# Masked row extrema written to SBUF, exponentials in place there, mask products dropped, and a new order of two streams

**Profile.** One profiled execution on the slowest core, in us unless ns is written; L12 is line 12 of the kernel. 1 busy time (PEld: TensorE's weight loads), 2 busy tenths in 40 slices (PEclk: granted clock), 3 DMA queues, 4 the chain that ended last, 5 costly groups with the idle time before them and its releaser, 6 DMA issues.

```text
span 765.1 us, 12863 instructions; the slowest of 8 cores (758.7 to 765.1 us)
## 1 busy us (share of the span) xinstructions
PE 615.2 (80%) x4572; PEld 394.1 (52%) x4572; DVE 437.9 (57%) x1300; ACT 413.8 (54%) x1184; POOL 162.2 (21%) x248
## 2 busy tenths in 40 slices
PE   4987888776768989999998888787679678968556
PEld 4444545454236546667555565544544466645444
DVE  2568787874886845545744449665329333662222
ACT  0568776661111378882577656476456666535521
POOL 1000001011002920003810004433206200440000
PEclk9999998996879999999999999989999797898886
DMA  8900000000000000000000000200200200020000
GB/s 233 310 3 1 2 1 2 1 2 0 0 1 1 0 1 2 1 1 1 1 1 1 2 1 1 50 1 1 50 1 1 50 1 1 1 49 1 15 1 14
DMA packets 6204, 15.42 MB, mean 20 GB/s; under 512 B 957, under 2 KB 3389, under 8 KB 5630
## 3 DMA queue, kind: packets, MB, share of 16 engines
q1 hardware_dynamic: 6142, 14.61, 6.7%
HBM read 10.41 MB, written 0.52 MB: 14 GB/s over the span
## 4 chain that ended last, share of the span: by engine, by line
PE 53%; DVE 23%; ACT 14%; issue 6%; DMA 1%; POOL 1%; SPq 1%; POOLq 0%; ACTq 0%; DVEq 0%
PE ps L476 9%; PE ps L634 6%; ACT s_probs L907 5%; PE ps L505 5%; PE ps L489 5%; PE ps L621 5%; DVE s_turn L1269 4%; ACT s_probs L848 4%; DVE ps L1139 3%; PE ps L681 2%; PE ps L644 2%; PE ps L797 2%; DVE s_probs L1182 2%; PE ps L785 2%; ACT s_turn L826 2%
## 5 line engine op out<-in xcount | busy, mean ns | idle before, releaser
L1139 DVE CUSTOM_DVE_ANT_0 ps<-ps,causal 128x384 f32<-128x384 f32 (+3 forms) x256 | 119.0, 520 | 78.4 <-PE ps L476 78.3
L848 ACT ACTIVATE s_probs<-ps,s_nm 128x384 f32<-128x384 f32 (+3 forms) x256 | 134.1, 541 | 37.1 <-DVE s_nm L1139 28.5
L826 ACT COPY s_turn<-ps 128x512 f32<-128x512 f32 (+1 forms) x176 | 90.0, 537 | 62.8 <-PE ps L489 35.7
L476 PE MATMUL ps<-s_k,s_q 64*128 64x512 f32 (+3 forms) x384 | 73.2, 485 | 21.4 <-ACT s_probs L848 19.6
L489 PE MATMUL ps<-ident,s_probs 128*128 128x128 f32 x480 | 75.0, 286 | 8.1 <-ACT s_turn L826 5.2
L489 PEld LDWEIGHTS ps<-ident,s_probs 128*128 128x128 f32 x480 | 52.4, 143 | 40.1 <-issue 33.5
L505 PE MATMUL ps<-s_turn,s_v 128*64 128x128 f32 (+1 forms) x960 | 69.9, 286 | 1.7 <-ACT s_turn L826 1.7
L1026 POOL COPY s_tmp<-s_inv 128x512 f32<-128x512 f32 x32 | 19.7, 615 | 234.6 <-DVE s_inv L1151 165.2
L505 PEld LDWEIGHTS ps<-s_turn,s_v 128*64 128x64 f32 (+1 forms) x960 | 51.4, 131 | 33.7 <-issue 17.7
L907 ACT ACTIVATE s_probs<-ps,s_nm,s_rn 128x128 f32<-128x128 f32 x128 | 57.0, 478 | 10.8 <-DVE s_nm L1236 10.7
L634 PE MATMUL ps<-wqkv,s_hT 128*128 128x512 f32 x96 | 53.9, 669 | 10.1 <-ACT s_hT L975 6.5
(11 more groups left out here) (165 smaller groups left out, 1069.7 us busy)
## 6 DMA issues: line engine op xcount, KB each, us to landing
s_vs<-s_v SPq DMA_DIRECT2D x4, 512.0 KB, 5.6
w1qkv<-in_w1qkv_dram SPq DMA_DIRECT2D x1, 1536.0 KB, 10.0
wqkv<-in_wqkv_dram SPq DMA_DIRECT2D x1, 1536.0 KB, 14.6
s_vs<-s_v SPq DMA_DIRECT2D x4, 384.0 KB, 3.8
s_vs<-in_wmod_dram SPq DMA_DIRECT2D x2, 384.0 KB, 4.9
w<-in_w_dram SPq DMA_DIRECT2D x1, 768.0 KB, 6.7
gw<-in_gw_dram SPq DMA_DIRECT2D x1, 682.0 KB, 18.1
s_x<-in_x_dram SPq DMA_DIRECT2D x2, 256.0 KB, 7.5
```

What stands on the lines that cost most here:

```text
L476: ins = pe.matmul(st.bank(e)[:, at:at + n], q[rows_, qt * P:(qt + 1) * P], st.k[rows_, k, 0:n], start=True, stop=True)
L826: act.copy(st.turn[:, (2 * i + e) % TURN_SLOTS, 0:n], turns_in.bank(st, "p", r, i, e)[:, 0:n]).then_inc(turns_in.emptied(st, "p", r, i, e), 1)
L848: ins = act.activation(st.probs[:, slot % PROB_SLOTS, at:at + n], st.bank(e)[:, at:at + n], ACT.Exp, bias=st.nm[:, col:col + 1], scale=-1. ...
L1139: ins = dve.tensor_tensor_reduce(out=part, in0=part, in1=causal[:, N - n:], op0=ALU.add, op1=ALU.min, scale=1.0, scalar=BIG, accum_out=st. ...
```

**Starting point.**

| what | before |
|---|---|
| median of 3 runs, us | 769.75 (769.22 to 795.93) |
| profiled execution, us | 766.85 |
| its span on the slowest core, us | 765.1 |
| mean granted TensorE clock of that core | 0.915 |
| TensorE busy, us (share of the span) | 615.2 (80%) |
| VectorE busy, us | 437.9 (57%) |
| ScalarE busy, us | 413.8 (54%) |
| GpSimd busy, us | 162.2 (21%) |

**Computes.**

```python
# differential attention (scores of two halves, one softmax minus lam times the other)
A1 = jnp.where(causal, einsum(Q1, K1) * scaling, neg_inf); A2 = ...
attn = softmax(A1) - lam * softmax(A2)
# feed-forward with a pick: 8 blocks of 64 columns
quant_mask = jnp.argmax(mask_logits, axis=-1)
relu = jax.nn.relu(einsum(xf, w1p[j, quant_mask]))
# causal attention of 16 heads
weights = softmax(jnp.where(mask, scores, NEG_INF))
# local attention
mask = (i < j) | (i > j + WINDOW) | (j == -1)
attn = softmax(jnp.where(mask, sim, -finfo.max))
```

**Patch.**

- The masked minimum of a head is written by VectorE to the SBUF buffer of the probabilities; ScalarE takes the exponentials there in place. The next scores wait for VectorE's step. The buffer has 8 slots instead of 6, and its wait moves from ScalarE to VectorE.
- In the local attention the mask products are gone; VectorE adds the band and takes the maximum in four pieces of 128 columns per head instead of one reduction.
- In the feed-forward with the pick, the four tiles are staggered with two buffers each, and one product of each tile moves from VectorE to GpSimd.
- The weights of the local layers are loaded only after the feed-forward, into memory that the early weights used; one zero fill and one wait for it go, and a value load becomes smaller.
- ORDER has new tables on all engines. A copy routine for VectorE is added that nothing calls.

```diff
-PROB_SLOTS, TURN_SLOTS = 6, 4
+PROB_SLOTS, TURN_SLOTS = 8, 4
...
 ORDER = {
...
-        (1, 1), (0, 2), (1, 1), (0, 7), (1, 2), (0, 1), (1, 1), (0, 1), (1, 1), (0, 1), (1, 1), (0, 1), (1, 3), (0, 1), (1, 4), (0, 1), (1, 1), (0, 1), (1,
+        (1, 1), (0, 13), (1, 1), (0, 1), (1, 2), (0, 1), (1, 2), (0, 1), (1, 2), (0, 1), (1, 1), (0, 3), (1, 2), (0, 3), (1, 2), (0, 2), (1, 1), (0, 3), (1,
...
         def pe_scores(pe, st, A, r, i, s):
-                pe.wait_ge(st.exped.sem, st.exped.at(2 * cell, r))
+                pe.wait_ge(st.maxed.sem, st.maxed.at(2 * cell, r))
...
         def pe_local(pe, st, r):
-                        pe.wait_ge(st.exped.sem, st.exped.at(2 * i, r))
-                    for p in range(2):
+                        pe.wait_ge(st.maxed.sem, st.maxed.at(3 * i - 1, r))
+                    for g in range(2 * NT):
+                        k0 = max(HALF * (g - 1), 0)
                         for e in range(2):
                             half = slice(HALF * e, HALF * e + HALF)
-                            pe.matmul(st.bank(e)[HALF * p:HALF * p + HALF, :], identb[half, half], bands[half, P * p:P * p + N], start=True, stop=False)
...
         def act_exp(act, st, A, r, i, s, e):
-                ins = act.activation(st.probs[:, slot % PROB_SLOTS, at:at + n], st.bank(e)[:, at:at + n], ACT.Exp, bias=st.nm[:, col:col + 1], scale=-1.0,
+                part = st.probs[:, slot, at:at + n]
+                ins = act.activation(part, part, ACT.Exp, bias=st.nm[:, col:col + 1], scale=-1.0,
...
         def dve_max(dve, st, A, r, i, s, e):
+            slot = 2 * cell + e
+            if slot >= PROB_SLOTS:
+                if s:
+                    dve.wait_ge(st.joined.sem, st.joined.at(i - 1))
+                else:
+                    turns_in.wait_full(dve, st, "p", r, (slot - PROB_SLOTS) // (2 * A.parts), e)
...
-                part = st.bank(e)[:, at:at + n]
-                ins = dve.tensor_tensor_reduce(out=part, in0=part, in1=causal[:, N - n:], op0=ALU.add, op1=ALU.min, scale=1.0, scalar=BIG, accum_out=st.nm[:, col:col + 1])
+                ins = dve.tensor_tensor_reduce(out=st.probs[:, slot % PROB_SLOTS, at:at + n], in0=st.bank(e)[:, at:at + n], in1=causal[:, N - n:], op0=ALU.add, op1=ALU.min, scale=1.0, scalar=BIG, accum_out=st.nm[:, col:col + 1])
...
         def dve_local(dve, st, r):
-                        ins = dve.tensor_reduce(st.peak[:, 4 * e:4 * e + 4], st.bank(e).rearrange("p (t n) -> p t n", n=P), AX.X, ALU.max, negate=True)
+                        for t in range(NT):
+                            ins = dve.tensor_tensor_reduce(out=st.probs[:, slot % PROB_SLOTS, t * P:(t + 1) * P], in0=st.bank(e)[:, t * P:(t + 1) * P],
+                                                           in1=bands[:, min(t, 1) * P:min(t, 1) * P + P], op0=ALU.add, op1=ALU.max, scale=1.0, scalar=-BIG,
+                                                           accum_out=st.peak[:, 4 * e + t:4 * e + t + 1])
...
         def pool_stream(pool, st):
+            for t in range(NT):
+                pool.wait_ge(st.f_eq.sem, st.f_eq.at(t + 1))
+                pool.tensor_tensor(blocks(st.eq[t % 2]), blocks(st.eq[t % 2]), rev.unsqueeze(1).to_broadcast([P, FB, FX]), ALU.mult).then_inc(st.f_cand.sem, 1)
...
         def dve_stream(dve, st):
-            for t in range(NT):
+            for t in range(NT + 2):
+                if t >= 2:
+                    dve.wait_ge(st.f_mask.sem, st.f_mask.at(t - 1))
...
-                dve.tensor_tensor(blocks(st.eq), blocks(st.eq), rev.unsqueeze(1).to_broadcast([P, FB, FX]), ALU.mult).then_inc(st.f_cand.sem, 1)
```

More of the change, by code:

```diff
@@ L81, in host_tables @@
     band = np.where((c[None, :] >= a[:, None]) & (c[None, :] <= a[:, None] + WIN), 0.0, NEG).astype(f)
-    first = np.where(c[None, :] < HALF, NEG, band).astype(f)
+    first = np.where(c[None, :] <= a[:, None], 0.0, NEG).astype(f)
     quarters = (i[:, None] // 32 == np.arange(4)[None, :]).astype(f)
@@ L87, in host_tables @@
         "rope": rope, "xpos": xpos, "ident": np.eye(P, dtype=f),
-        "causal": causal, "bands": np.concatenate([first] + [band] * NT, 1), "quarters": quarters,
+        "causal": causal, "bands": np.concatenate([np.where(i[:, None] < HALF, first, band), band], 1), "quarters": quarters,
         "shift": np.concatenate([down, carry], 1), "rev": (FX - np.arange(FX)).astype(f)[None, :],
@@ L258, in adaln_kernel @@
         turns_in = Turns(ctx, nc, [ps[:, 6 + n, :] for n in range(2)])
-        ident, identb, shift = sb("ident", [P, P]), sb("identb", [P, P], BF16), sb("shift", [P, 2 * P])
+        ident, shift = sb("ident", [P, P]), sb("shift", [P, 2 * P])
         down, carry = shift[:, 0:P], shift[:, P:2 * P]
         causal = sb("causal", [P, N])
-        bands = sb("bands", [P, N + P], BF16)
+        bands = sb("bands", [P, 2 * P])
         cols = sb("cols", [P, a["cols"].shape[1]])
@@ L273, in adaln_kernel @@
         ones = sb("ones", [1, P])
-        w0 = sb("w0", [P, 6 * 256])
         wo0 = sb("wo0", [P, 2, D])
         lamd, neglam = sb("lamd", [P, 2, H0]), sb("neglam", [P, H0])
-        m1, m2 = sb("m1", [P, FL]), sb("m2", [FL + 1, FB * FX])
-        fw1, fw2 = sb("fw1", [P, FB * FX]), sb("fw2", [P, 4, D])
+        early = sb("early", [P, FL + 3 * FB * FX])
+        m1, m2 = early[:, 0:FL], early[0:FL + 1, FL:FL + FB * FX]
+        fw1 = early[:, FL + FB * FX:FL + 2 * FB * FX]
+        fw2 = early[:, FL + 2 * FB * FX:].rearrange("p (j n) -> p j n", n=D)
         cT, cE = sb("cT", [P, 2, B]), sb("cE", [P, 2, B])
@@ L281, in adaln_kernel @@
         w1qkv, w1out = sb("w1qkv", [P, 3 * H1 * DH1]), sb("w1out", [P, 8, D])
-        rope, xpos = sb("rope", [P, 2, NT, DH1]), sb("xpos", [P, 4, NT, DHW])
+        rope = sb("rope", [P, 2, NT, DH1])
+        xpos = early[:, 0:4 * NT * DHW].rearrange("p (w t d) -> p w t d", w=4, t=NT)
         turns = sb("turns", [P, DEPTH, 4, NT, DHW])
         wqkv, wow = sb("wqkv", [P, DEPTH, 3 * INNER]), sb("wow", [P, DEPTH, 4, D])
+        w0 = wqkv[:, 0, :]
         gw1, gw2 = sb("gw1", [P, DEPTH, 2 * HID]), sb("gw2", [P, DEPTH, NC, D])
@@ L309, in __init__ @@
                 self.ssn, self.rn, self.nw = (sb(n(w), [P, 64]) for w in ("ssn", "rn", "nw"))
-                self.mx = sb(n("mx"), [P, 2, FB])
+                self.mx = sb(n("mx"), [P, 4, FB])
                 self.prods = [self.turn[:, 2 * i:2 * i + 2, :] for i in range(2)]
@@ L317, in __init__ @@
                 self.lrT = self.k[0:FL + 1, 0, :]
-                self.eq, self.mask, self.hid0 = (self.probs[:, i, :] for i in range(3))
+                self.eq, self.hid0 = ([self.probs[:, 2 * n + t, :] for t in range(2)] for n in range(2))
                 self.aT = self.q
@@ L342, in __init__ @@
                 self.normed = signal(n("normed"), 4, 4)
-                self.vs_zero = signal(n("vs_zero"), 1, 1)
                 self.vs_moved = signal(n("vs_moved"), 32, 32)
                 self.scores = signal(n("scores"), 4 * CELLS, 2 * CELLS, 2 * CELLS, 2 * PAIRS, 2 * PAIRS)
-                self.maxed = signal(n("maxed"), 4 * CELLS, 2 * CELLS, 2 * CELLS, PAIRS, PAIRS)
+                self.maxed = signal(n("maxed"), 4 * CELLS, 2 * CELLS, 2 * CELLS, 3 * PAIRS, 3 * PAIRS)
                 self.exped = signal(n("exped"), 4 * CELLS, 2 * CELLS, 2 * CELLS, 2 * PAIRS, 2 * PAIRS)
@@ L352, in __init__ @@
                 self.inverse = signal(n("inverse"), 0, PAIRS, PAIRS, PAIRS, PAIRS)
-                self.peaked = signal(n("peaked"), PAIRS, PAIRS)
                 self.fold = signal(n("fold"), CELLS)
@@ L399, in adaln_kernel @@
         wmod = [wmods[:, 6 * D * l:6 * D * (l + 1)] for l in range(2)]
-        bandf = late.k[:, 2:4, :].rearrange("p t n -> p (t n)")[:, 0:N + P]
         lam = late.k[:, 0:1, :].rearrange("p o (n f) -> p (o n) f", n=4)
@@ L407, in adaln_kernel @@
             "layer0": [(w0[:, :], a["w0"]), (causal[:, :], a["causal"]), (lam, a["lam"].partition_broadcast(P))],
-            "masks": [(bandf, a["bands"]), (rows[:, :], a["rows"].partition_broadcast(P)), (wo0[:, :, :], a["wo0"])],
+            "masks": [(bands[:, :], a["bands"]), (rows[:, :], a["rows"].partition_broadcast(P)), (wo0[:, :, :], a["wo0"])],
             "ffn0": [(m1[:, :], a["m1"]), (m2[:, :], a["m2"]), (fw1[:, :], a["fw1"]), (fw2[:, :, :], a["fw2"])],
@@ L414, in adaln_kernel @@
         loaded = {part: ctx.enter_context(nc.semaphore("loaded_" + part)) for part in loads}
-        s_const, s_silu, s_modc, s_mod, s_gate, s_lam, s_masks, s_wo0, s_turns = (ctx.enter_context(nc.semaphore("s_" + w)) for w in (
-            "const", "silu", "modc", "mod", "gate", "lam", "masks", "wo0", "turns"))
+        s_const, s_silu, s_modc, s_mod, s_gate, s_lam, s_wo0, s_turns = (ctx.enter_context(nc.semaphore("s_" + w)) for w in (
+            "const", "silu", "modc", "mod", "gate", "lam", "wo0", "turns"))
         CONSTS = 6 + B
@@ L436, in _ @@
             sp.dma_start(streams[1].x[:, :, :], x_dram[1]).then_inc(streams[1].x_loaded.sem, 16)
```

(183 more changed lines are left out.)

**After the run.** New time over old: 0.9477, so faster.

| what | before | after |
|---|---|---|
| median of 3 runs, us | 769.75 | 729.1 (729.09 to 729.49) |
| ratio of after to before (95% interval) | | 0.9477 (0.9449 to 0.9504) |
| span of the profiled core, us | 765.1 | 727.3 |
| TensorE busy, us | 615.2 | 602.0 |
| TensorE idle in the span (span less busy), us | 149.9 | 125.3 |

The change makes the kernel 5.2% faster. Of the 37.8 us by which the span shrinks, 24.6 are idle time of TensorE that is gone and 13.2 are time in which it was busy.

The account below looks back on a forecast made before the run. It took TensorE, busy 615 of 765 us, as the largest part of the chain of waits, and the pick as bound by VectorE. Sum: 22 + 5 + 9 - 10 = 26 us less, 744 us, range 718 to 770.

Parts of the forecast that it names:

- Order as a mere risk: New static order fits badly, in-order engines wait on the wrong stream: about 785 us; slower by over 2% given 0.12.
- The release: Before scores and local mask products: VectorE frees banks earlier, most of 41 us idle can go; 22 us counted.
- TensorE's own work: Local attention: the dropped mask products are 7.5 us of TensorE; 5 us of gain counted.
- The local maxima on VectorE: Local attention: 128 pieces, 58 us of VectorE instead of 20.5, mostly hidden by slower ScalarE; 10 us loss counted.
- The pick: VectorE-bound pick: 5.5 us of products move to GpSimd, 9.2 us wait for logits mostly goes; 9 us counted.
- The exponentials: ScalarE's exponentials keep their 541 ns when they read SBUF.

Follow-up runs that it names:

- the changed code with the streams together: Kernel after with only ORDER changed: ready step first, streams kept together up to the pick; 723.27 us, about 0.940 of the kernel before.

**Why the prediction was right, and where its sizes were off.**

The forecast was 744 us with a range of 718 to 770, faster; measured were 729.1 us against 769.75. The direction was right, and so was the main term, score banks that VectorE frees earlier; the gain was 40.6 us where 26 were counted. The sum left out the order and the clock, so that it came this near is in part luck.

**The main cause: score banks that are free before the exponentials, together with an order that uses them.** In the kernel before, TensorE stood 47.2 us before the first matmuls of a cell (scores, or mask products in the local layers) and waited for ScalarE's exponentials; after, 12.7 us of waits for VectorE stand there. With the late wait put back in the changed code, and an order laid for it (each engine takes the step that is ready first), the kernel took as long as before (ratio 0.9993, interval 0.9966 to 1.002), although the mask products, the pick's stagger and the shorter VectorE instructions were all in it. The changed code with the early release and an order laid in the same way took 723.3 us, 46 us less than the kernel before. With the tables of the kernel before in both, the wait alone made a ratio of 1.0104 instead of 0.9906, 15 us. So the release is needed for nearly all of the gain, and the rest of the change brings nothing measurable in the kernel's time without it (on the quickest core of either profiled execution 753.1 us against 758.7, some 6). What the rest adds beside the release is not shown: no run had the release without it.

**Order as a mere risk: mis-stated.** The forecast added the parts of the code as if the order were neutral, and named the new order only as the way to a loss. Most of the gain hangs on it: the changed code with the old tables gave a ratio of 0.9906, about 7 us, and its own tables 0.9477. The old tables were laid for a program whose scores start late; which of their steps hold the changed code up was not traced. A new order alone helps as little: two orders laid anew on the kernel before gave 0.9967 and 1.0168. How far the streams are apart is not what made the difference; the changed code was as fast with the streams 9 us apart at the pick's end as with 99.

**The release: 22 us counted, of 41 us of waits.** It is the right term, and its size depends on the order: 15 us with the old tables, and 46 between the two kernels with laid orders (37 between their quickest cores, 753.1 and 716.5 us; the two ran on different chips). The 41 us had left out one group of score matmuls; all waits behind exponentials were 47.2. In the kernel after, TensorE's idle time fell by 24.6 us in all, the pick included, since waits moved: in the local attention the transposes now wait 17.0 us for VectorE's scaling, 9.4 before.

**TensorE's own work: 5 us counted, 13.2 measured on the slowest core.** This term of the sum was 8 us too small. The mask products were 7.5 us, all gone; the remaining 5.7 us are the same matmuls, at a higher granted clock (0.925 against 0.915 in the mean). That the clock is all of it is not shown: the changed code with the streams together was busy 602.3 us at 0.938. The forecast had no term for the clock. In the stretch from 170 to 215 us, which has 249 matmuls where it had 91, TensorE was busy 40.2 of the 45 us instead of 29.2, and its clock went from 0.77 to 0.96. The other way round, the slowest core of the changed code with the old tables was busy 622.4 us instead of 602.0 for the same 4508 matmuls, at 0.65 in the pick, and with the late release and an order laid for it 625.9. With the laid orders the local layers ran at 0.95 and 0.91 without the waits for exponentials, and with them at 0.83 and 0.73 on the slowest core. The Trainium skill, TensorE: Matmul & The Clock Gate, section What's actually happening, says that the array's default is the throttled state and that activity releases it. These traces agree in the sign. How much it costs differs by core: in that last execution the quickest core had 0.87 in the local layers, was granted 0.924 in the mean and was busy only 607.4 us.

**The local maxima on VectorE: a loss of 10 us counted, from 38 us more of VectorE; it was 18.** The forecast took pieces of 315 ns with reads of 142 ns, 58 us, 38 more than the reductions. They took 281 and 83 ns, 38.4 us, 18 more. And as the same saving came to all other extrema, 20.8 us, VectorE's total fell from 437.9 to 429.5 us instead of rising. The step that failed was to price an instruction by a row that writes to PSUM when the new one writes to SBUF. What the 18 us cost on the path was not measured by itself; TensorE's waits for local extrema are 4.8 us.

**The pick: 9 us counted.** VectorE's wait for logits in it fell from 9.2 to 0.5 us, as was said, though with the old tables it stayed at 7.9. With both streams at the pick, the time from the first stream's residual before it to the second stream's behind it was 63.6 us before and 56 with the changed code and the order laid for it, 7 less; with the old tables it rose to 71. In the kernel after, the two picks lie apart and can't be set against it.

**The exponentials: said to keep their 541 ns.** They took 557 in the mean, and 717 instead of 695 at 512 columns, but the read of their sums fell from 216 to 191 ns; together they cost ScalarE 190.4 us where they had cost 189.4. The Trainium skill, VectorE: DVE Perf Modes, section on the errata of instructions with an SBUF source, gives ScalarE a fixed cost of 224 cycles with an SBUF source and 172 with a PSUM source, at 1.2 GHz, an estimate of 43 ns more. The trace agrees in the sign; the measured 9 to 22 ns, by the width in the full attentions, decide.

Left open: the changed code with its own order and the late release was not run, nor was the early release without the other parts of the change. Each laid order is one of many, so a better one for the late release is not excluded. And the shares of the release and of the order can't be told apart by a sum: with the old order the release is worth 15 us, without the release the new orders nothing measurable, and both together 41 to 46. How much of the clock's fall goes with the waits was not told apart either: with the late release and an order laid for it, the four cores of one die were granted 0.884 to 0.897 in the mean, and those of the other 0.907 to 0.924.

**What to carry to other kernels.**

Look at what holds a PSUM bank: if the engine that must read the scores anyway can write them on to SBUF, the next matmuls need not wait for the slower exponentials. Lay a static order anew after such a change, and judge the change with an order that fits it: here the same code gave 0.99 with the old tables and 0.94 to 0.95 with fitting ones. When idle time of TensorE goes, allow for the clock as well: its busy time may fall with it.

**What the runs showed of the hardware.**

The fused add-and-minimum on VectorE is cheaper here when it writes to SBUF than when it writes back in place to the PSUM bank that it reads: 684 against 716 ns at 512 columns, 288 against 315 at 128, and the read of its accumulator behind it 83 against 142 ns. The other runs of the changed code are within 3 ns of this, whatever their order. Before and after:

```profile
L1139 DVE CUSTOM_DVE_ANT_0 ps<-ps,causal 128x512 f32<-128x512 f32 x64 | 43.0, 716 | 33.8 <-PE ps L476 33.8
```

```profile
L1138 DVE CUSTOM_DVE_ANT_0 s_probs<-ps,causal 128x512 f32<-128x512 f32 x64 | 41.8, 684 | 21.6 <-PE ps L474 21.6
```

Whether the memory or the writing in place makes the difference was not told apart. Over the 256 extrema of the full attentions that is 20.8 us of VectorE (119.0 + 36.3 before, 113.3 + 21.2 after).

The same 4508 matmuls kept TensorE busy for 602.0 to 625.9 us on the slowest cores, by the order and the waits around them and the clock that was granted; within one execution (the changed code with the late release and its laid order) it was 607.4 us on one core, at a mean clock of 0.924, and 625.9 on another, at 0.887.
